# A graph network with mixtures of experts: rows of the projections made one block ahead, and the eight-expert layer computed on rows sent to their experts' tiles

## The chip, the cores and the metric

The kernel runs on one core of a Trainium2 chip. The time is that of one execution on the device, from the start to the end on that core, in microseconds (us). Lower is better.

## The reference, cut to what matters

A state x of 6250 rows by 256 (fp32) passes four layers, each added to it: a two-layer graph attention over 100,000 edges, a mixture of four experts whose gates come from a graph attention of its own, a weighted neighbour sum with a two-layer network, and a mixture of eight experts. The change is about the last one (and about the small projections in front of several). The last one, cut:

```python
xf = layernorm(x)                               # [6250, 256]
gate_scores = xf @ Wg + bg                      # [6250, 8]
_, idx = top_k(gate_scores, 2)
mf = one_hot(idx, 8).sum(axis=-2)               # two ones in each row, no weights
h = gelu(einsum('td,edh->teh', xf, W1) + b1)    # W1: [8, 256, 512]
y = einsum('teh,ehd->ted', h, W2) + b2          # W2: [8, 512, 256]
x = x + einsum('ted,te->td', y, mf)
```

So each row needs two of the eight experts, and the two outputs are added without weights.

## The kernel before

The state `pg.X` stays in SBUF as NB = 49 blocks of P = 128 rows by D = 256. The program is a list of phases, one function call each, with a barrier between them; inside a phase each engine has its own instruction list, and semaphores order them. Matrix products are fp32.

`row_stats` computes mean and 1/std of all rows. `project` (called p1 to p5) normalises each block, transposes it on PE (TensorE), copies the transposes (ACT), multiplies by a weight matrix, and then does what the caller wants: p1 and p2 (width 256) and p3 (width 16) split the attention terms on DVE (`attend`, L666 to L669 and L648) and store the row to a table in DRAM; p5 (width 8) adds the bias and keeps the score (`keep`, L834); p4 has no weights and only stores normalised rows. On DVE each loop round j does `normalise(j)` and then `post(j - 1)`, in this order:

```python
def body(j, r, g):
    normalise(j, r, g)
    ...
        post(j - 1, 1 - r, g - (1 - r))
```

PE's round j transposes block j+1 and then multiplies block j (L869, L880). So the transposes of block j+1 wait for DVE's `normalise(j+1)`, which stands behind `post(j - 1)` in DVE's list, and that waits for ACT's copy of PE's product of block j-1.

`weighted_sums` (g4) walks 844 chunks of 128 edges: POOL gathers the source rows from DRAM by an indirect DMA (L1663, ring of 16 buffers), DVE makes a one-hot matrix (L1681), PE multiplies (L1718), and DVE adds the product to the block of the accumulator whose number it reads from a table with `value_load` (L1693).

`select_experts` (w5) writes `gate8`, which is 1 for the two best experts of a row and 0 else. `experts` (e2 with E = 8; e1 with E = 4 in the second layer) then computes all experts on all rows. Seven blocks form a group. PE transposes the seven blocks (L1578), and for each expert makes the hidden values, `up`, in 16 matmuls of 448 columns with the weights stationary (L1589), and the outputs, `down`, in 28 matmuls of 256 columns (L1602):

```python
up(0)
for e in range(1, E):
    up(e)
    down(e - 1)
down(E - 1)
```

ACT copies the transposes (L1558) and applies bias and Gelu (L1566); DVE adds the output bias (L1545) and adds gate times output to X (L1548). All four wait for the weights of all experts first (`s_w`, loaded by SP in L1525 to L1529).

`sort_edges`, at the start of the program, scatters records of 16 or 32 bytes per partition with indirect DMAs by POOL (L592); these are the only scatters of the kernel before.

## Time and profile before

| | |
|---|---|
| time, median of 3 runs (lowest, highest) | 11781.88 us (11776.23, 11784.46) |
| time of the profiled execution | 11780.55 us |
| its span, first to last instruction | 11778.8 us |
| granted TensorE clock, mean (1 is 2.4 GHz) | 0.794 |
| busy share: PE, DVE, POOL, ACT | 75%, 65%, 43%, 34% |

The stages, by the time at which they lie in the span:

| stage | us from the span's start |
|---|---|
| three sorts of edges | 0 to 2095 |
| p1, attention g1 | 2095 to 3890 |
| p2, attention g2 | 3890 to 5700 |
| p3, attention g3, its gates | 5700 to 7900 |
| four experts (e1) | 7900 to 8620 |
| p4 | 8684 to 8749 |
| weighted sums (g4) | 8749 to 9848 |
| the network behind them (m4) | 9848 to 10140 |
| p5, the router | 10178 to 10292 |
| eight experts (e2) | 10306 to 11755 |
| output stored | 11756 to 11779 |

How to read it: the time of an execution is the span and some 2 us around it. The stages stand behind one another with a barrier between, so a stage that becomes shorter by some us makes the kernel shorter by as much, unless it made the next one wait. The busy shares are averages over stages with different limits. In the rows, names are given without the number of the phase: `p_y` is the y of every `project`, `e_pu` of both `experts`.

### The profile page before, as it was taken

The numbers are of one execution on the slowest core, as the hardware profiler recorded it, in microseconds if no ns is written. First come the engines' busy times: TensorE is split into PE (matmuls) and PEld (weight loads), VectorE is DVE, ScalarE is ACT, GpSimd is POOL, SyncE is SP. The second block draws the span as 40 slices with busy tenths as digits, with TensorE's granted clock in tenths as the row PEclk, the third lists the DMA queues.
The fourth block names the chain that finished last, engine by engine and source line by source line (L and its number), as shares of the span: only waits on it lengthen the run. The fifth ranks groups of instructions, "written<-read, shape, count | busy, mean of one in ns | idle before, by whom it ended". The sixth has DMA issues, their size and how long they took to land. (4 is left out here: it accounts for less than half of the span.)

```text
span 11778.8 us, 185090 instructions
## 1 busy us (share of the span) xinstructions
PE 8844.3 (75%) x51832; PEld 6455.5 (55%) x52376; DVE 7624.1 (65%) x18962; ACT 3977.4 (34%) x12347; POOL 5028.8 (43%) x4906
## 2 busy tenths in 40 slices
PE   4353189379998379998278998879957886389999
PEld 2222169267776257777257777656633334256666
DVE  7879599279998478998578888752245554522222
ACT  1506212156666156666133333322200001022221
POOL 0707426067775067776056666530017772000000
PEclk8575565589999589999578888779976657599999
DMA  0000000034346134336011112850013332010000
GB/s 27 2 6 2 8 1 3 23 94 101 100 100 82 43 90 100 100 100 88 24 14 12 12 12 12 11 23 0 0 47 105 105 105 45 0 33 0 0 0 22
DMA packets 277369, 486.03 MB, mean 41 GB/s; under 512 B 107706, under 2 KB 181279, under 8 KB 276384
## 3 DMA queue, kind: packets, MB, share of 16 engines
q0 software_dynamic: 199840, 405.52, 19.9%
q1 hardware_dynamic: 76672, 70.49, 1.8%
q8 instruction: 366, 6.00, 0.2%
q14 instruction: 491, 4.02, 0.1%
HBM read 438.40 MB, written 37.53 MB: 40 GB/s over the span
## 5 line engine op out<-in xcount | busy, mean ns | idle before, releaser
L1004 POOL DMA_INDIRECT g_g<-table_gat,g_node x1976 | 2016.5, 1021 | 812.7 <-issue 521.0
L1297 PE MATMUL g_p_o<-g_msg,g_ohf 128*128 128x260 f32 (+1 forms) x6520 | 1373.1, 351 | 218.3 <-issue 217.4
L1004 POOL DMA_INDIRECT g_g<-table_ffn,g_node x1284 | 1235.7, 962 | 649.4 <-DVE g_msg L1105 337.2
L1261 PE MATMUL g_p_mx<-g_elt,headsel 128*128 128x128 bf16 x13040 | 1397.7, 235 | 93.8 <-issue 48.3
L1261 PEld LDWEIGHTS g_p_mx<-g_elt,headsel 128*128 128x128 bf16 x13040 | 1026.0, 106 | 562.7 <-issue 227.1
L1663 POOL DMA_INDIRECT g_g<-table_gin,g_node x844 | 804.3, 953 | 1207.5 <-DVE g_lane L660 950.6
L1297 PEld LDWEIGHTS g_p_o<-g_msg,g_ohf 128*128 128x128 f32 x6520 | 1072.0, 200 | 336.9 <-issue 247.8
L1545 DVE TENSOR_TENSOR e_t<-e_pd,e_b2s 128x256 f32<-128x256 f32 x588 | 249.6, 424 | 1469.2 <-PE e_pd L1602 1469.2
L1039 DVE TENSOR_REDUCE g_tf<-g_p_mx 128x4 f32<-128x2048 f32 x494 | 1126.4, 2280 | 34.0 <-PE g_p_mx L1263 22.0
L1263 PE MATMUL g_p_mx<-negbig,g_noh 128*128 128x512 bf16 x2716 | 1133.1, 417 | 6.1 <-issue 6.1
L1589 PE MATMUL e_pu<-e_yt,e_w1s 128*128 128x448 f32 x2688 | 1051.1, 551 | 6.6 <-ACT e_yt L1558 6.6
L1602 PE MATMUL e_pd<-e_w2s,e_hid 128*128 128x256 f32 x4704 | 1026.7, 379 | 0.0
L1718 PE MATMUL g_p_o<-g_g,g_oh 128*128 128x256 f32 x1688 | 865.6, 626 | 214.5 <-issue 114.9
L1274 PEld LDWEIGHTS g_p_g<-g_tab,g_oht 128*128 128x128 f32 x6520 | 868.4, 199 | 259.0 <-DVE g_tab L1082 238.1
L1218 ACT ACTIVATE g_msg<-g_g,g_msg 128x64 f32<-128x64 f32 x3952 | 988.9, 332 | 8.1 <-DVE g_msg L1098 8.1
L1602 PEld LDWEIGHTS e_pd<-e_w2s,e_hid 128*128 128x128 f32 x4704 | 894.8, 190 | 142.9 <-issue 26.0
L1274 PE MATMUL g_p_g<-g_tab,g_oht 128*128 128x8 f32 x6520 | 835.4, 255 | 157.0 <-DVE g_tab L1082 156.9
L1188 ACT ACTIVATE g_oht<-g_p_t 128x512 f32<-128x512 bf16 x815 | 486.8, 597 | 1380.5 <-PE g_p_t L1251 1378.8
L1566 ACT ACTIVATE e_hid<-e_pu,e_b1s 128x448 f32<-128x448 f32 x672 | 425.6, 633 | 1285.2 <-PE e_pu L1589 1245.7
L1589 PEld LDWEIGHTS e_pu<-e_yt,e_w1s 128*128 128x128 f32 x2688 | 522.3, 195 | 503.9 <-issue 488.8
L1718 PEld LDWEIGHTS g_p_o<-g_g,g_oh 128*128 128x128 f32 x1688 | 391.4, 283 | 688.3 <-DVE g_oh L1681 539.5
L1039 DVE TENSOR_REDUCE g_tm<-g_p_mx 128x4 f32<-128x1024 f32 x642 | 753.0, 1214 | 13.8 <-PE g_p_mx L1263 12.8
(473 smaller groups left out, 14507.9 us busy)
## 6 DMA issues: line engine op xcount, KB each, us to landing
g_g<-table_gat,g_node POOLq DMA_INDIRECT x1976
g_g<-table_ffn,g_node POOLq DMA_INDIRECT x1284, 2.7
g_g<-table_gin,g_node POOLq DMA_INDIRECT x844, 2.7
table_gat<-p_tb SPq DMA_DIRECT2D x98, 135.0 KB, 1.9
hidden_rows<-h SPq DMA_DIRECT2D x7, 896.0 KB, 4.0
h_again<-hidden_rows SPq DMA_DIRECT2D x7, 896.0 KB, 10.9
table_gin<-p_y SPq DMA_DIRECT2D x49, 128.0 KB, 1.7
X<-in_x SPq DMA_DIRECT2D x1, 6144.0 KB
```

Source lines behind the costliest of these rows:

```text
L1004: eng.indirect_dma_start(out=gath[i % NG][:, t, :], out_offset=None, in_=table, in_offset=bass.IndirectOffsetOnAxis(ap=node[:, i, t:t + 1] ...
L1039: eng.tensor_reduce(out, p_mx[:, TP * half:TP * (half + 1), :, :].rearrange("p t h e -> p h t e"), AX.XY, ALU.max).then_inc(s_mr, 1)
L1188: eng.activation(oht[r % 4][:, :, :], p_t[:, :, 0:P], ACT.Copy, bias=1.0, scale=-1.0)
L1218: last = eng.activation(msg[r % 2][:, t, h, 0:dh], gath[r][:, t, h * dh:(h + 1) * dh], ACT.Copy, scale=msg[r % 2][:, t, h, dh:W])
L1261: eng.matmul(p_mx[:, t, h, :], pg.headsel[:, h, :], elt[r % 2][:, t, :], start=(h == 0), stop=False, skip_group_check=True)
L1263: last = eng.matmul(p_mx[:, t, :, :], noh[r % 4][:, t, :], pg.negbig[:, :, :], start=False, stop=True, skip_group_check=True)
L1274: x = eng.matmul(p_g[:, t, 0:2 * HEADS], oht[r % 4][:, t, :], tab[r % 2][:, :, :], start=True, stop=True)
L1297: x = eng.matmul(p_o[r % 2][:, 0:HEADS * W], ohf[r % 4][:, t, :], msg[r % 2][:, t, :, :], start=(t == 0), stop=(t == T - 1))
L1589: last = eng.matmul(pu[u % 4][:, 0:HALF], w1s[:, e, k, f * P:(f + 1) * P], yt[:, k, half * HALF:(half + 1) * HALF], start=(k == 0), stop=( ...
L1602: last = eng.matmul(pd[u % 2][:, 0:D], hid[e % 2][:, f, j * P:(j + 1) * P], w2s[:, e, f, :], start=(f == 0), stop=(f == FC - 1))
L1663: eng.indirect_dma_start(out=gath[c % NG][:, :], out_offset=None, in_=table, in_offset=bass.IndirectOffsetOnAxis(ap=node[:, c:c + 1], axis ...
L1718: eng.matmul(p_o[c % NO][:, 0:D], oh[c % NO][:, :], gath[c % NG][:, :], start=True, stop=True).then_inc(s_o, 1)
```

## The change

Four edits are made.

1. In `project`, where there are weights (p1, p2, p3, p5), `normalise(0)` comes ahead of the loop, and round j normalises block j+1 into the other buffer.
2. A buffer `rows_in` in DRAM for 106 tiles of 128 rows (13.9 MB) is filled with zeros during `weighted_sums`: POOL sets a tile of zeros, SP stores it 16 times behind its loads of the records.
3. The call of `experts` with E = 8 becomes `chosen_experts`. From `gate8` it counts rows per expert (two matmuls and a chain on DVE) and gives each row a place in a tile of each of its two experts, `place`, and each tile an owner, `owneri`. DVE normalises the 49 blocks, and POOL scatters each to its two places in `rows_in` (98 indirect DMAs). When all have landed, SP loads the NX = 2 * 49 + 8 = 106 tiles in turn. Each tile is transposed, multiplied with its owner's W1 (read at an address that `value_load` gives), biased on DVE, put through Gelu on ACT, transposed, multiplied with W2, biased, and stored to `rows_out`. When all are stored, POOL gathers each block's two outputs (98 indirect DMAs) and DVE adds them to X.
4. `experts` with E = 4 stays as it is.

The diff, cut to its core:

```diff
@@ project, on DVE
+            if w is not None:
+                normalise(0, 0, 0)
             def body(j, r, g):
-                normalise(j, r, g)
+                if w is None:
+                    normalise(j, r, g)
+                elif not isinstance(j, int) or j + 1 < NB:
+                    normalise(j + 1, 1 - r, g + r)
@@ weighted_sums
+    ZC = (2 * NB + 8) * D // 16
+            eng.wait_ge(s_ze, 1)                                   # SP
+            parts = cleared.rearrange("(p r) d -> p (r d)", p=P)
+            for k in range(16):
+                eng.dma_start(parts[:, k * ZC:(k + 1) * ZC], zero[:, :]).then_inc(s_cl, 16)
+            eng.wait_ge(s_cl, 256)
+            eng.memset(zero[:, :], 0.0).then_inc(s_ze, 1)          # POOL, ahead of the gathers
@@ build
-            experts(pg, "e2_", 8, ..., gate)
+            chosen_experts(pg, "e2_", 8, ..., gate, rows_in, rows_out)
@@ chosen_experts (new): F = 512, NX = 2 * NB + E, RING = 8, RL = 6
+        # SP: loads of w1s, w2s, b1s, b2s, then
+            for r in range(RING):
+                eng.wait_ge(s_sc[r], 32 * uses(NB, RING, r))
+            for t in range(NX):
+                wait(eng, s_ty, t - RL + 1)
+                eng.dma_start(yin[t % RL][:, :], rows_in[t * P:(t + 1) * P, :]).then_inc(s_ld[t % RL], 16)
+                if t >= RL - 1:
+                    store(t - RL + 1)
+        # POOL
+            eng.wait_ge(s_pos, 2)
+            for j in range(NB):
+                r = j % RING
+                eng.wait_ge(s_y, j + 1)
+                for k in range(2):
+                    eng.indirect_dma_start(out=rows_in, out_offset=...place[:, j, k:k + 1]...,
+                                           in_=y[r][:, :], ..., bounds_check=NX * P - 1,
+                                           oob_is_err=False).then_inc(s_sc[r], 16)
+            for r in range(RL):
+                eng.wait_ge(s_st[r], 16 * uses(NX, RL, r))
+            for i in range(2 * NB):
+                r = i % RING
+                wait(eng, s_x, i - RING + 1)
+                eng.indirect_dma_start(out=y[r][:, :], in_=rows_out, in_offset=...place...).then_inc(s_ga[r], 16)
+        # DVE: chain of 19 operations on counts and places, then
+            for j in range(NB):
+                wait(eng, s_sc[j % RING], 32 * (j // RING))
+                normalised(eng, pg, y[j % RING][:, :], pg.X, j).then_inc(s_y, 1)
+            for i in range(NX + 2):
+                if i < NX:
+                    hidden_bias(i)      # value_load of the owner; wait s_up; hb = pu + b1s[owner]
+                if i >= 2:
+                    output_bias(i - 2)  # value_load of the owner; wait s_dn; ob = pd + b2s[owner]
+            for i in range(2 * NB):
+                eng.wait_ge(s_ga[i % RING], 16 * (i // RING + 1))
+                eng.tensor_tensor(x, x, y[r][:, :], ALU.add).then_inc(s_x, 1)
+        # ACT, round i: copy of tile i-1's hidden transposes, of tile i+1's row transposes, Gelu of tile i
+        # PE
+            for i in range(NX + 2):
+                if i < NX:
+                    up(i)                # value_load, then 2 matmuls of 512 columns
+                if 1 <= i <= NX:
+                    transpose_hidden(i - 1)   # 4
+                if i + 1 < NX:
+                    transpose_rows(i + 1)     # 2
+                if i >= 2:
+                    down(i - 2)          # value_load, then 4 matmuls of 256 columns
```

What stands in the engines' lists. DVE's list at the start of the first projection, before; `p1_tb0` and `p1_tb1` are the two row buffers of the table, `p1_pf` PE's products:

```order
L719 TENSOR_SCALAR p1_y<-X,mean,rstd 128x256 x2
L666 CAST p1_tb0<-p1_tb0 128x4
L667 TENSOR_TENSOR p1_rest<-p1_tb0 128x4
L668 CAST p1_tb0<-p1_rest 128x4
L669 TENSOR_TENSOR p1_tb0<-p1_rest,p1_tb0 128x4
L648 TENSOR_SCALAR erp<-p1_pf0 128x8
L719 TENSOR_SCALAR p1_y<-X,mean,rstd 128x256
```

and with the change:

```order
L719 TENSOR_SCALAR p1_y<-X,mean,rstd 128x256 x3
L666 CAST p1_tb0<-p1_tb0 128x4
L667 TENSOR_TENSOR p1_rest<-p1_tb0 128x4
L668 CAST p1_tb0<-p1_rest 128x4
L669 TENSOR_TENSOR p1_tb0<-p1_rest,p1_tb0 128x4
L648 TENSOR_SCALAR erp<-p1_pf0 128x8
L719 TENSOR_SCALAR p1_y<-X,mean,rstd 128x256
```

One more L719 (a normalise) stands ahead of the first group of small operations; from there on the lists read alike, but each L719 is that of a block one later.

PE's list inside the eight experts before, the end of one expert's `up` and the beginning of `down`:

```order
L1589 MATMUL e2_pu3<-e2_yt,e2_w1s 128x448
L1589 MATMUL e2_pu2<-e2_yt,e2_w1s 128x448
L1589 MATMUL e2_pu3<-e2_yt,e2_w1s 128x448
L1602 MATMUL e2_pd0<-e2_w2s,e2_hid0 128x256 x4
L1602 MATMUL e2_pd1<-e2_w2s,e2_hid0 128x256 x4
```

and with the change, one round of the tile loop (`owneri` is the table of owners, `pu`, `ph`, `py`, `pd` are the PSUM tiles of up, hidden transposes, row transposes and down):

```order
L1829 TENSOR_LOAD e2_owneri
L1829 ISA x2
L1843 ISA
L1843 MATMUL e2_pu0<-e2_w1s,e2_yt0 128x512
L1843 ISA
L1843 MATMUL e2_pu0<-e2_w1s,e2_yt0 128x512
L1852 MATMUL e2_ph1<-ident,e2_hid1 128x128 x4
L1835 MATMUL e2_py1<-ident,e2_yin5 128x128 x2
L1829 TENSOR_LOAD e2_owneri
L1829 ISA x2
L1860 ISA
L1860 MATMUL e2_pd0<-e2_w2s,e2_ht0 128x256
```

What was a long run of matmuls with fixed addresses is now two, four (transposes), two (transposes) and four matmuls, each of the six real ones behind a register instruction (ISA), and a register load (TENSOR_LOAD) ahead of up and of down.

ACT's list at the start of the tile loop with the change; before, each group of seven blocks had a load ahead of its copies and another ahead of its Gelus:

```order
L1804 ACTIVATE e2_yt0<-e2_py0 128x256
L1804 ACTIVATE e2_yt1<-e2_py1 128x256
L1820 ACT_TABLE_LOAD
L1820 ACTIVATE e2_hid0<-e2_hb0 128x512
L1809 ACTIVATE e2_ht0<-e2_ph0 128x512
L1804 ACTIVATE e2_yt0<-e2_py0 128x256
L1820 ACTIVATE e2_hid1<-e2_hb1 128x512
L1809 ACTIVATE e2_ht1<-e2_ph1 128x512
```

One table load stands there, ahead of the first Gelu, and none behind it; copies and Gelus then alternate for all 106 tiles.

## Rows read from the trace of the kernel before

**Rows 1.** Busy time by stage: window, length, busy us of each engine, PEclk, DMA share, GB/s

```profile
2124.50:2368.70 244.20, 122.74 (x294) 73.35 (x294) 60.83 (x295) 37.89 (x98) 0.00 (x0) 0.50 0.08 27
3920.50:4156.30 235.80, 121.59 (x294) 72.75 (x294) 55.00 (x295) 37.89 (x98) 0.00 (x0) 0.51 0.08 28
5749.10:5931.50 182.40, 68.00 (x294) 61.00 (x294) 60.91 (x295) 28.10 (x98) 0.00 (x0) 0.50 0.03 4
10178.20:10291.80 113.60, 66.15 (x294) 61.07 (x294) 28.04 (x98) 18.77 (x49) 0.00 (x0) 0.50 0.00 0
10306.20:11754.60 1448.40, 1392.28 (x5026) 956.57 (x5026) 375.35 (x833) 320.07 (x511) 0.00 (x0) 0.97 0.02 7
8800.00:9700.00 900.00, 729.84 (x1430) 331.19 (x1431) 492.21 (x1430) 0.00 (x0) 682.04 (x716) 0.62 0.36 105
```

**Rows 2.** Chain that ended last, in the experts' stage: start, length, work

```profile
10326.30 10.50 DMA e_b2s<-in_L_ffn_b
...
11705.22 12.09 PE e_pd L1602 x56
11717.30 12.03 PE e_pu L1589 x32
```

**Rows 3.** Timeline of one block of the first projection: start, length, engine, line, [idle before]

```profile
2164.30 0.41 DVE L719 TENSOR_SCALAR p_y<-X,mean,rstd 128x256 f32 x1 [0.28 <-DVE erp L648]
...
2164.77 0.69 PE L869 MATMUL p_pt<-ident,p_y 128*128 128x128 f32 x2 [2.40 <-DVE p_y L719]
...
2165.25 2.02 PE L880 MATMUL p_pf<-p_wt,p_yt 128*128 128x272 f32 x4
...
2167.39 0.39 ACT L898 ACTIVATE p_tb<-p_pf 128x264 f32<-128x264 f32 x1 [1.51 <-PE p_pf L880]
2167.90 0.17 DVE L666 CAST p_tb<-p_tb 128x4 bf16<-128x4 f32 x1 [3.19 <-ACT p_tb L898]
...
2168.82 0.17 DVE L648 TENSOR_SCALAR erp<-p_pf 128x8 f32 x1 [0.15 <-DVE p_tb L669]
2169.56 0.41 DVE L719 TENSOR_SCALAR p_y<-X,mean,rstd 128x256 f32 x1 [0.57 <-DVE erp L648]
```

**Rows 4.** Timeline of the weighted sums, one chunk on DVE

```profile
9511.03 0.34 DVE L1681 TENSOR_SCALAR g_oh<-count,g_lane,g_wgt 128x128 f32<-128x128 f32 x1
9511.56 0.42 DVE L1693 TENSOR_TENSOR acc_gin<-acc_gin,g_p_o 128x256 f32 x1 [0.19 <-PE g_p_o L1718]
```

**Rows 5.** POOL's indirect transfers: gathers, one sort's scatters by line, its quiet end

```profile
8771.13 0.95 POOL L1663 DMA_INDIRECT g_g<-table_gin,g_node  x1 [950.62 <-DVE g_lane L660]
8772.39 0.95 POOL L1663 DMA_INDIRECT g_g<-table_gin,g_node  x1 [0.30 <-issue]
...
L592 POOL DMA_INDIRECT records_src<-ss_code,ss_dest x221: 975/1460/2012, 1649.4 to 2082.1; - x111
...
2080.83 0.97 POOL L592 DMA_INDIRECT records_src<-ss_code,ss_dest  x1 [0.30 <-issue]
2082.11 0.97 POOL L592 DMA_INDIRECT records_src<-ss_code,ss_dest  x1 [0.30 <-issue]
```

**Rows 6.** DMA issues: queue, count, KB each, median us from issue to landing

```profile
table_gat<-p_tb SPq DMA_DIRECT2D x98, 135.0 KB, 1.9
...
e_w2s<-in_L_ffn_W SPq DMA_DIRECT2D x1, 4096.0 KB, 25.8
...
records_src<-ss_code,ss_dest POOLq DMA_INDIRECT x221, 2.6
```

**Rows 7.** Timeline of the choice of experts, one DVE operation

```profile
10293.75 0.52 DVE L1472 TENSOR_TENSOR w_tmp<-score 128x343 f32<-128x343 f32 x1
```

**Rows 8.** Expert stages by line: durations in ns min/median/max, first and last start

```profile
L1578 PEld LDWEIGHTS e_pt<-ident,e_y x196: 137/182/232, 7915.4 to 11556.4; 128*128 128x128 f32 x196
...
L1558 ACT ACT_TABLE_LOAD  x14: 1283/1283/1283, 7914.7 to 11526.7; - x14
...
L1566 ACT ACTIVATE e_hid<-e_pu,e_b1s x672: 633/633/635, 7925.2 to 11729.4; 128x448 f32<-128x448 f32 x168
```

More of the change, by code:

```diff
@@ L1616, in weighted_sums @@
+def weighted_sums(pg, tag, ncol, table, rec_dram, bmap_dram, acc, cleared):
     nc = pg.nc
@@ L1633, in weighted_sums @@
         p_o = [pg.ps(ctx, tag + f"p_o{r}", [P, 512]) for r in range(NO)]
+        zero = pg.sb(ctx, tag + "zero", [P, ZC])
+        s_ze = pg.sem(ctx, tag + "zeros_ready")
+        s_cl = pg.sem(ctx, tag + "rows_cleared")
         s_rec = pg.sem(ctx, tag + "records_loaded")
@@ L1890, in build @@
                 for k, n in (("dst", NCH_MAIN), ("ffn", NCH_FFN), ("src", NCOL))}
+        rows_in, rows_out = (dram(k, ((2 * NB + 8) * P, D), F32) for k in ("expert_rows_in", "expert_rows_out"))
         constants(pg)
@@ L1938, in build @@
             project(pg, "p4_", pg.X, True, None, D, table)
-            weighted_sums(pg, "g4_", NCOL, table, rec["src"], bmap["src"], acc)
+            weighted_sums(pg, "g4_", NCOL, table, rec["src"], bmap["src"], acc, rows_in)
             isomorphism_mlp(pg, "m4_", acc, ins["L1_gnn_W1"], ins["L1_gnn_b1"], ins["L1_gnn_W2"], ins["L1_gnn_b2"],
@@ L1949, in build @@
             select_experts(pg, "w5_", score, gate, 8)
-            experts(pg, "e2_", 8, ins["L1_ffn_W1"], ins["L1_ffn_b1"], ins["L1_ffn_W2"], ins["L1_ffn_b2"], gate)
+            chosen_experts(pg, "e2_", 8, ins["L1_ffn_W1"], ins["L1_ffn_b1"], ins["L1_ffn_W2"], ins["L1_ffn_b2"], gate,
+                           rows_in, rows_out)
         store_output(pg)
```

201 lines of the change are left out of this document (200 added, 1 removed).

## The prediction, made before the changed kernel was run

> **What bounds the kernel now.** I read the page first (its shares are in the table above: no engine is busy all the time), so the kernel is a row of stages with different limits, and each edit is priced in its own stage. Then I read the busy time by stage, the chain that ended last, and the timelines of the places that the diff touches.
>
> The last stage, the eight experts, runs from 10306.2 to 11754.6, 1448.4 us; PE is busy for 1392 of them and PE's granted clock is 0.97 [rows 1]. The chain [rows 2] says the same: first 31 us in which everything waits for the weights (the last lands at 10336.8), then PE alone, "up" pieces of 12.03 us for 32 records and "down" pieces of 12.09 us for 56. One matmul of fp32 leaves two records. So a 448-column matmul costs 0.752 us, 1.68 ns a column, and a 256-column one 0.432 us. This stage is bound by TensorE's work, at the upper of its two levels (2.4 GHz), and less work there is less time, until another engine becomes the limit.
>
> The four projections with weights are another thing. Their granted clock is 0.50, the lower level (1.2 GHz), and no engine is busy for more than about 60% [rows 1]. One block of the first one [rows 3] shows a ring: DVE normalises (0.41), PE transposes and then runs the matmuls of the block before (2164.77 to 2167.27, 2.5 us), ACT copies, DVE does five small operations (2167.90 to 2168.99), and only then normalises the next block, at 2169.56. PE waits 2.40 us for such a row (the idle time in brackets). 49 blocks in 244.2 us are 4.98 each. Work is serial because the next normalise stands behind the small operations.
>
> **The change, part by part.**
>
> *Rows made ahead (L719 in four projections).* In the two attention projections, the gate's and the router's, block j+1 is normalised before the small operations of block j-1. y for the next transposes is then ready while PE is still in its matmuls. What remains is the largest of: PE at the low clock 2.5 us a block; DVE 0.41 + 1.09 + some 0.43 of loop gaps = 1.93; the ring over two blocks, matmul end, ACT copy, small operations, normalise, transposes, matmul (about 4.7 for two, 2.35 each); and the store, which must land before its buffer is reused (about 4 us for two blocks, with 1.9 to land [rows 6]). I take 2.35 for the first, 2.3 for the second (its copy is 0.29), 2.05 for the third (32 columns, so PE needs 1.4 and DVE leads) and 1.4 for the router's (PE 1.35, DVE about 1.0). With 3 us of start each: 244 to 118, 236 to 116, 182 to 103, 114 to 72. That is **-367 us**. Bounds: the DVE figures (1.95, 1.85, 1.95, 1.3) give -421; a quarter us of new gaps (2.7, 2.7, 2.4, 1.7) gives -311.
>
> *Zeroing 13.9 MB during the weighted sums.* 16 stores of 868 KB go out behind the record loads. The first gather starts only at 8771.1 [rows 5], 22 us into the stage; two 4 MB weight loads, one behind the other, landed in 25.8 us [rows 6], so 13.9 MB are about 45 us of transfer. Some 25 us of it lie beside gathers, which POOL issues every 1.26 us and which fill a ring of 16 (20 us of cover). I take **+10 us**, bounds 0 and +45 (nothing hidden).
>
> *The last stage, before its tile loop.* New: two 392-column matmuls at the low clock, about 3 us; 19 chained DVE operations, of which most have 392 elements (a 343-element one costs 0.52 [rows 7]), one scan, two of 848 elements: about 13.5 us. **16.5 us.** The weights (11 MB) load behind this and the scatters, so the wait of 31 us is gone; without that cover it would come back. Then 98 scatters on POOL. The nearest rows are the sort's scatters: 1.28 us apart when DVE is quiet (0.97 busy, 0.30 between), while over the whole sort of that list their median is 1.46 and the longest 2.01 [rows 5]. DVE has only 49 normalises of 0.41 here, so I take the quiet ones. 98 x 1.28 and a little = **127 us** (bounds 124, as the gathers, and 172, at the median with its 0.30 between). Landing takes 2.6 [rows 6], then the tile loads by SP land, 2 more, and hand-overs: **7 us**.
>
> *The tile loop.* 106 tiles, always, of 128 rows. PE per tile: up, two matmuls of 512 columns, 2 x 0.86 = 1.72; down, four of 256, 1.73; six transposes at about 0.19, the spacing of the weight loads (182 ns median [rows 8]), 1.14. Sum 4.59. ACT has three operations, 0.39 for a copy of some 256 [rows 3] and twice at most 0.70 for 512, by the 0.633 of 448 [rows 8], 1.8 in all; DVE has 0.42 for 256 [rows 4] and 0.69 for 512; both are far below PE. SP only issues two transfers. The gelu of a tile is ready 2.3 us after its up, and is wanted only after down and the next up, 3.4 us later; the copied transposes for the next up are ready while down runs. So PE stays fed and I expect the clock of before. New on PE are two register loads per tile and a register instruction ahead of each of six matmuls, with no row of PE like it. The nearest are DVE's loads of the block number in the weighted sums: between the end of the one-hot (9511.37) and the start of the addition whose address the load gives (9511.56) lie 0.19 us [rows 4], so such a load costs 0.2 at most beside a running operation. I add 0.3 per tile: 4.9 x 106 = **519 us**. Lower bound 4.4 (transposes faster, nothing exposed), 466; upper bound 6.5, if every one of the 12 fp32 weight loads of the matmuls stands bare behind its register instruction (12 x 0.15), 689. First and last tiles **6 us**.
>
> The Trainium skill (DMA: Bandwidth & Descriptors, "Latency and other measured facts") puts the floor of a tensor_load near 600 ns. By that rule two of them on PE would add 1.2 us a tile, an estimate of 127 us over the loop; the DVE rows disagree as far as a load hidden behind another operation can show it.
>
> *Table loads.* ScalarE now alternates Copy and Gelu; before, each round of both paid two loads of 1.28 us (28 in all; half of them in [rows 8]). The rows of ScalarE in the section on the change have one load, ahead of the first Gelu, so nothing is added. If each tile paid two, ACT would need 1.8 + 2.6 = 4.4 us, still below PE. The Trainium skill (ScalarE: Activation LUTs, "Table sets: the hidden batching unit") says the same thing as that single load: copy is in every set.
>
> *Gathering back.* POOL waits for all stores, then 98 gathers 1.26 us apart [rows 5], 0.42 of DVE each beside them: **123.5 us**, and 5 for the two hand-overs. Nothing lies beside this stretch or beside the scatters: PE is idle for some 275 us that did not exist before. That is the price of the change.
>
> Sum of the stage: 16.5 + 127 + 7 + 519 + 6 + 123.5 + 5 = 804, against 1448: **-644 us**. The output store is as before.
>
> Total against the profiled execution's own 11780.6 (span 11778.8, 1.3 below the median of the runs): 11780.6 - 367 + 10 - 644 = **10780 us**, 8.5% less.
>
> **Rivals.**
> 1. *PE's loop has bubbles*: register loads and bare weight loads make a tile 6.0 to 6.5 us. For it: no row shows PE with register operands. Against: a matmul of 0.43 or 0.86 us leaves the sequencer time. Price at 6.5: +170, 10950 us. The skill's 600 ns would land here. 19%.
> 2. *PE's clock stays at the lower level in the loop.* In the weighted sums PE has pauses each 1.26 us and is granted 0.62 [rows 1]. There the columns cost double: about 9.2 a tile, +456, 11236 us. Against: the pauses there are half of the time, here a tenth. 5%.
> 3. *Rows ahead bring half or less*, because the store's landing or the ring over two blocks holds: +180, 10960 us. 8%.
> 4. *Scatters slowed by the weight loads or by their 1 KB rows* to 3 us each: +170, 10950 us. The gathers move as many bytes at 1.26, the rows of the sort's scatters have 16 or 32 bytes. 4%.
> 5. *Slower than before*: each of the 196 indirect transfers would have to be waited for singly, in a chain of issue, DRAM and hand-over. It decides from 6.4 us apiece (1000 us of gain / 196 = 5.1 above 1.27). A lone one takes 1.3 + 2.6 = 3.9, and rings of eight blocks stand against it. At 8 us: 12100 us. 3%.
> 6. *It doesn't do what it says* (gain of the experts eaten, total within 0.2%): 1%.
>
> **How the numbers follow.** The forecast's own case, 60%: 10780, with its bounds partly spent 10660 to 10900. The range must leave no more than 2 in 10 out: up to the upper ends of rivals 1, 3 and 4, **10650 to 10990**. About 0.2% (24 us) is what a measurement of this kernel can tell from no change. Faster by more than that: 60 + 19 + 5 + 8 + 4 = 96%; same 1%; slower 3%.
>
> **What would show it.** The last stage about 804 us long; POOL's scatters 1.28 apart and gathers 1.26; between them 106 tiles at 4.9 us with PE over 90% busy and a granted clock near 1; one table load; L719 in the first projection followed by small operations of two blocks before and blocks 2.35 us apart; the weighted sums no more than 10 us longer. Wrong would make it: a tile above 6 us, a clock near 0.5 in the loop, projection blocks above 3 us, or indirect transfers above 2 us.

## The result, and the profile after

| | before | after |
|---|---|---|
| time, median (lowest, highest) | 11783.17 us (11776.23, 11797.35), 4 runs | 10658.51 us (10656.33, 10660.05), 4 runs |
| span of the profiled execution | 11778.8 us | 10658.1 us |
| granted TensorE clock, mean | 0.794 | 0.789 |

The ratio is 0.9044, with a 95% interval of 0.9028 to 0.906: 9.6% less time. 10780 was forecast, with a range of 10650 to 10990. The time lies in the range, 121.5 us below the forecast and only 8 above the lower end. That distance is the subject of what follows.

The stages of the kernel after, as in [rows 1]: p1, p2, p3, p5; the whole last stage; its four parts (places, scatters and first tile, tile loop, gathers and what follows them). Columns: window, its length, busy us of PE, PE's weight loads, DVE, ACT, POOL (operations), granted clock, share of the DMA engines, GB/s.

```profile
2123.20:2229.90 106.70, 71.06 (x294) 44.01 (x294) 58.55 (x293) 37.88 (x98) 0.00 (x0) 0.97 0.18 62
3780.50:3885.40 104.90, 71.41 (x294) 44.77 (x294) 53.17 (x296) 36.78 (x98) 0.00 (x0) 0.96 0.18 63
5479.40:5579.70 100.30, 67.88 (x294) 61.03 (x294) 58.75 (x295) 28.20 (x98) 0.00 (x0) 0.50 0.05 7
9835.90:9899.50 63.60, 61.71 (x294) 59.15 (x294) 28.09 (x98) 18.82 (x49) 0.00 (x0) 0.50 0.00 0
9912.00:10634.00 722.00, 440.82 (x1912) 307.98 (x1912) 191.83 (x383) 148.94 (x319) 189.88 (x197) 0.80 0.28 91
9912.00:9927.80 15.80, 2.95 (x4) 1.18 (x4) 11.72 (x28) 0.00 (x0) 0.23 (x1) 0.50 0.81 292
9927.80:10058.30 130.50, 0.66 (x2) 0.29 (x2) 20.11 (x46) 0.38 (x1) 96.06 (x98) 0.50 0.43 156
10058.30:10497.50 439.20, 437.21 (x1906) 306.51 (x1906) 118.33 (x212) 148.56 (x318) 0.00 (x0) 1.00 0.21 63
10497.50:10634.00 136.50, 0.00 (x0) 0.00 (x0) 41.68 (x98) 0.00 (x0) 93.59 (x98) 0.52 0.33 95
```

The four projections fell from 776.0 us to 375.5, 400.5 less. PE's clock is now at the upper level in the first two (0.97, 0.96); before it was 0.50 in all four [rows 1]. In the other two it still is, though PE is busy for 68% and 97% of their time. The loop of tiles takes 439.2 us, with PE busy for 437.2 of them at the full clock. Scatters and gathers take 130.5 and 136.5 us, in which PE stands still.

One tile in the timeline of the kernel after (start, length, engine, line, and in brackets the idle time before it and what ended it):

```profile
10250.94 1.88 PE L1843 MATMUL e_pu<-e_w1s,e_yt 128*128 x4
...
10252.66 0.60 PE L1852 MATMUL e_ph<-ident,e_hid 128*128 128x128 f32 x4
...
10252.97 0.69 DVE L1776 TENSOR_TENSOR e_hb<-e_pu,e_b1s 128x512 f32<-128x512 f32 x1 [1.29 <-PE e_pu L1843]
...
10253.10 0.38 PE L1835 MATMUL e_py<-ident,e_yin 128*128 128x128 f32 x2
...
10253.30 0.60 ACT L1809 ACTIVATE e_ht<-e_ph 128x512 f32<-128x512 f32 x1 [2.71 <-PE e_ph L1852]
10253.32 1.89 PE L1860 MATMUL e_pd<-e_w2s,e_ht 128*128 x8
...
10255.05 1.88 PE L1843 MATMUL e_pu<-e_w1s,e_yt 128*128 x4
```

From one up (L1843) to the next are 4.11 us: two matmuls of 512 columns take 1.72 (10250.94 to 10252.66), the six transposes 0.66 (to 10253.32), four matmuls of 256 columns 1.73 (to 10255.05). Nothing is left for the register loads. DVE and ACT wait for PE in every tile; PE waited for ACT four times in the whole loop, 2.7 us in all, and never for DVE.

The indirect transfers, by line (L1721 scatters, L1729 gathers: ns min/median/max, first and last start), what DVE waited for ahead of its normalise, and the table load of ScalarE:

```profile
L1721 POOL DMA_INDIRECT expert_rows_in<-e_y,e_place x98: 979/979/1021, 9927.8 to 10052.5; - x98
...
  DVE e_y L719: 86.9, 41
...
L1729 POOL DMA_INDIRECT e_y<-expert_rows_out,e_place x98: 949/953/1133, 10500.2 to 10622.4; - x98
...
L1820 ACT ACT_TABLE_LOAD  x1: 1283/1283/1283, 10062.6 to 10062.6; - x1
```

The 98 scatters start from 9927.8 to 10052.5, 1.286 apart, the 98 gathers from 10500.2 to 10622.4, 1.260 apart. DVE waited 86.9 us in all for a buffer whose scatter had not landed (the weights still coming in raise a landing from 2.4 to at most 8.4 us), but POOL, which has eight blocks of cover, hardly waited for DVE. One table load is left in the stage.

### The profile page after: what moved, and what is told of

It reads as the page before. It is cut to its first block and busy times, and to the rows that moved or that the text cites. A ratio compares the mean times of both kernels' runs of the same rounds, so it can differ in the third digit from the quotient of the medians.

```text
span 10658.1 us, 179626 instructions
## 1 busy us (share of the span) xinstructions
PE 7804.6 (73%) x48718; PEld 5753.7 (54%) x49262; DVE 7434.4 (70%) x18509; ACT 3807.2 (36%) x12155; POOL 5228.8 (49%) x5104
## 3 DMA queue, kind: packets, MB, share of 16 engines
q8 instruction: 381, 6.24, 0.2%
## 5 line engine op out<-in xcount | busy, mean ns | idle before, releaser
L1968 DVE TENSOR_TENSOR acc_gin<-acc_gin,g_p_o 128x256 f32 x844 | 355.5, 421 | 497.4 <-PE g_p_o L1993 484.2
L1033 DVE TENSOR_TENSOR g_noh<-count,g_lane 128x512 bf16<-128x512 f32 x815 | 563.7, 693 | 3.9 <-issue 3.8
L1123 DVE SCALAR_TENSOR_TENSOR acc<-acc,g_corr,g_p_o 128x65 f32 x1976 | 542.5, 278 | 24.5 <-PE g_p_o L1303 20.5
L1097 DVE TENSOR_TENSOR g_z<-g_p_g,g_g 128x32 f32<-128x32 f32 x815 | 156.2, 192 | 577.6 <-PE g_p_g L1280 576.6
L1202 ACT ACTIVATE g_ohf<-g_noh 128x512 f32<-128x512 bf16 x815 | 499.3, 613 | 0.7 <-issue 0.3
L875 PE MATMUL p_pt<-ident,p_y 128*128 128x128 f32 x392 | 110.4, 377 | 510.6 <-DVE p_y L719 386.9
```

The source lines that it names most:

```text
L1033: eng.tensor_tensor(noh[r % 4][:, :, :], pg.count[:, :].unsqueeze(1).broadcast_to([P, T, P]), lo.unsqueeze(2).broadcast_to([P, T, P]), ALU ...
L1123: last = eng.scalar_tensor_tensor(out=a, in0=a, scalar=corr[r % 4][:, h:h + 1], in1=p_o[r % 2][:, h * W:(h + 1) * W], op0=ALU.mult, op1=AL ...
L1202: eng.activation(ohf[r % 4][:, :, :], noh[r % 4][:, :, :], ACT.Copy, bias=1.0, scale=-1.0)\
```

## Where the 1120.7 us of the two profiled spans lie

The projections give 400.5. The last stage, to the issue of the output store, ran from 10306.2 to 11755.9 before and from 9913.9 to 10635.2 after: 1449.7 against 721.3, 728.4 less. Against both stands the network behind the weighted sums (m4), about 8 us longer though no edit touches it. The rest is about a microsecond: the zeroing moved the first gather from 22.05 us into the weighted sums to 22.07, the 844 gathers are issued within 1060.4 us as before (1060.3), and first to last work there is some 1 us longer (1100.0 against 1099.0).

## Experiments

Changes are shown against the kernel named. Times of other versions are medians; the kernel before ran on the same chip beside each of them (11783.5 to 11790.4).

**The two parts apart.** Against the kernel before, one with only this edit in `project`:

```diff
+            if w is not None:
+                normalise(0, 0, 0)
...
-                normalise(j, r, g)
+                if w is None:
+                    normalise(j, r, g)
+                elif not isinstance(j, int) or j + 1 < NB:
+                    normalise(j + 1, 1 - r, g + r)
```

> The kernel before with one part of the change alone: in the projections the next block is normalised ahead of the small operations of the last one; experts and weighted sums as before. Theory (the two parts are independent): the four projections shorten by the 400.5 us of the full change (776.0 to 375.5) and nothing else moves, so 11783 - 400 = 11383 us, and the first projection again reaches TensorE's upper clock (granted 0.97 after, 0.50 before). The multilayer perceptron behind the weighted sums, which took 168.7 us before and 177.1 after, stays at 168.7, as the weighted sums ahead of it have no zeroing stores here. Rival: the extra 8.4 us of it come with earlier stages or from execution to execution; then it is near 177 here too and the total 11391.

Measured: 11390.0 us, ratio 0.966 (0.9644 to 0.9677), 400 us less than the kernel before beside it. In its profile m4's normalises run over 189.4 us, not 180.9:

```profile
L719 DVE TENSOR_SCALAR m_y<-X,mean,rstd x49: 395/405/415, 9518.9 to 9708.3; 128x256 f32 x46, 128x256 f32<-128x256 f32 x3
```

And the other part alone (the kernel after without the edit above):

> The other part alone: chosen experts and zeroing, projections as before. Theory: the last stage with its tail gives the 728 us of the full change, the zeroing costs about 1 us, and the multilayer perceptron behind the zeroed weighted sums is 8 us longer: 11783 - 728 + 8 + 1 = 11064 us. Rival for the perceptron: it stays at 168.7 and the total is 11056. If the parts hindered or helped each other, the two gains would not add up to the 1124.7 us of the change.

Measured: 11052.7 us, ratio 0.9376 (0.936 to 0.9392), 738 less. m4's normalises took 185.4 us. The gains, 3.40% and 6.24%, add up to 9.64%; the whole change gave 9.56%. So the two parts are independent, as the forecast had them. My theory of m4 falls: it is longer in the version without zeroing too, so the zeroing is not what makes it so.

**What a tile is made of.** Against the kernel after, TensorE and VectorE without the register loads. The tile's owner is then a fixed number and not the one computed, so some tiles meet the weights of another expert; operations and shapes stay the same:

```diff
-                return eng.value_load(owneri[0:1, t:t + 1], min_val=0, max_val=E - 1)
+                return t * E // NX
```

> The changed kernel, but TensorE and VectorE take a tile's expert from a number fixed in the program (tile x 8 / 106) in place of a register loaded from the computed list; the operations are the same in number and shape, and the computation differs in which expert some tiles meet. Theory: the two register loads a tile and the register instructions ahead of the matmuls run ahead in the sequencer and cost nothing, as 4.10 us is already two times 0.86, four times 0.43 and 0.65 for the transposes: the loop stays at 439 us and the tile at 4.10. Rival 1, my forecast's term: they cost 0.3 a tile and the arithmetic is cheaper than its rows: 3.80 us a tile, 407 us. Rival 2, the floor of 0.6 us a load: 2.9 us a tile.

Measured: 10650.5 us. PE's rows in the loop:

```profile
10243.19 1.88 PE L1843 MATMUL e_pu<-e_w1s,e_yt 128*128 128x512 f32 x4
10244.91 0.60 PE L1852 MATMUL e_ph<-ident,e_hid 128*128 128x128 f32 x4
...
10245.57 1.89 PE L1860 MATMUL e_pd<-e_w2s,e_ht 128*128 128x256 f32 x8
```

The tile's rows have the same lengths and distances (1.72 from up to the transposes, 0.66, then down); the loop's first and last up are 432.3 us apart, against 431.8. The registers cost nothing that a tile shows. (The 8 us less of the total lie in m4, whose normalises took 180.9 us here.) So my term of 0.3 a tile was wrong, and rival 2 of this run, 0.6 us a load, was too. The trace of the kernel after also has the loads themselves, on the queue of TensorE's instructions:

```profile
L1829 PEldq TENSOR_LOAD <-e_owneri x212: 295/301/492, 10057.1 to 10493.6; - x106
```

A load takes 0.30 us, and it runs ahead. Of the tile shown above, the load for down starts at 10250.8 and its register instructions end by 10252.0, while down starts on PE at 10253.32. The load for the next up starts at 10252.0, 3.0 us before that up (10255.05).

Then the other term, by more of it:

```diff
-                for f in range(FC):
+                for f in [*range(FC), *range(FC)]:
                     last = eng.transpose(ph[t % 2][:, f, :], hid[t % 2][:, f * P:(f + 1) * P], pg.ident[:, :])
```

> The changed kernel with each of the four transposes of the hidden rows made twice (into the same place), 106 x 4 more. Theory: TensorE's stream bounds the loop and a transpose in it costs 0.107 us, so a tile goes from 4.10 to 4.53 and the loop from 439 to about 485 us, the total to about 10704. Rival 1: they cost the 0.19 that I had taken from the spacing of the weight loads: 4.86 a tile, 520 us, total 10739. Rival 2: the loop is bound by the round of TensorE, ScalarE and VectorE and the transposes fill a gap: 4.10, no change.

Measured: 10705.7 us, 47 more than the kernel after.

```profile
10242.92 1.88 PE L1843 MATMUL e_pu<-e_w1s,e_yt 128*128 x4
10244.64 1.04 PE L1852 MATMUL e_ph<-ident,e_hid 128*128 128x128 f32 x8
...
10245.73 1.89 PE L1860 MATMUL e_pd<-e_w2s,e_ht 128*128 x8
10247.46 1.88 PE L1843 MATMUL e_pu<-e_w1s,e_yt 128*128 x4
```

4.54 us a tile: four more transposes cost 0.44, 0.109 each. This shows two things at once, that PE's stream is the bound of the loop (what was added to it was paid in full) and that a transpose in it costs 0.11 us, not the 0.19 that I had taken from the weight loads [rows 8].

**What bounds the projections now.** In the kernel after, two blocks of p1 on DVE and ACT. Behind them stands how long ACT's copy of the products (L904) waited for the store in that stage, and how long DVE stood still there, behind its own small operations and for ACT's copy (us in total, times, and for DVE the longest):

```profile
2177.48 0.41 DVE L719 TENSOR_SCALAR p_y<-X,mean,rstd 128x256 f32 x1 [0.28 <-DVE erp L648]
...
2179.88 0.39 ACT L904 ACTIVATE p_tb<-p_pf 128x264 f32<-128x264 f32 x1 [1.07 <-DMA table_gat<-p_tb]
2180.07 0.41 DVE L719 TENSOR_SCALAR p_y<-X,mean,rstd 128x256 f32 x1 [0.64 <-DVE erp L648]
2180.40 0.17 DVE L666 CAST p_tb<-p_tb 128x4 bf16<-128x4 f32 x1
...
2181.76 0.41 DVE L719 TENSOR_SCALAR p_y<-X,mean,rstd 128x256 f32 x1 [0.28 <-DVE erp L648]
...
2182.10 0.39 ACT L904 ACTIVATE p_tb<-p_pf 128x264 f32<-128x264 f32 x1 [0.71 <-PE p_pf L886]
...
2182.62 0.17 DVE L666 CAST p_tb<-p_tb 128x4 bf16<-128x4 f32 x1 [0.44 <-ACT p_tb L904]
...
  DMA table_gat<-p_tb: 17.7, 22
...
DVE p_y L719 <- DVE erp L648: 20.1, 44, 0.7
...
DVE p_tb L666 <- ACT p_tb L904: 16.0, 27, 2.7
```

Two normalises of the same kind of block lie 4.28 us apart, and 22 of the 49 copies wait for the store of two blocks before to land. That alone does not make the store the bound: the copy at 2179.88 waited 1.07 us for it, and DVE's next small operation followed its normalise at 2180.40 without a pause. Against the kernel after, four buffers for those rows (everything else stays at two):

```diff
-        tb = [pg.sb(ctx, tag + f"tb{r}", [P, row]) for r in range(2)]
+        RB = 4 if w is not None else 2
+        tb = [pg.sb(ctx, tag + f"tb{r}", [P, row]) for r in range(RB)]
...
-            rolled(eng, NB, 2, body, lead=2)
+            rolled(eng, NB, RB, body, lead=2)
```

> The changed kernel with four in place of two buffers for the rows that the projections store. Theory: with rows made ahead, the copy of a block's products waits for the store of two blocks before to land (ScalarE waits 1.07 and 0.71 us for it in the first projection); with four buffers that wait is gone and a block goes from 2.18 to DVE's own 1.93 to 2.0 us: first two projections 106.7 and 104.9 to about 97 each, total about -17 us to 10641. Rival: the wait for the store is only as long as another chain (small operations, normalise, transposes, matmul) allows; then a block stays at 2.18 and the total at 10658. The router's projection (1.30 us a block, TensorE busy 61.7 of 63.6 us) moves in neither case.

Measured: 10627.9 us (10618.0 to 10631.0), 31 less than the kernel after. In p1 of this version, what ACT's copy waited for and DVE's two pauses; then, for p3 of the kernel after, the copy's wait for the store:

```profile
  PE p_pf L887: 31.1, 49
...
DVE p_y L719 <- DVE erp L648: 14.7, 40, 0.7
DVE p_tb L666 <- ACT p_tb L905: 12.6, 26, 2.7
...
ACT p_tb L904 <- DMA table_ffn<-p_tb: 1.3, 1, 1.3
```

The wait for the store is gone, p1's window went from 106.7 us to 98.7, and a block takes 1.94 (first to last store of p1), which is the 1.93 that the forecast had worked out for DVE. The other projections became shorter too, by first to last block: p2 from 99.7 to 87.7 us, p3 from 96.1 to 87.5, the router's from 60.7 to 58.1. In all four it is 32 us. The router's projection stores no rows, and I had expected it not to move.

The edit has two halves that this run does not part: four buffers, and loops of DVE and ACT that go through four blocks in a turn in place of two. The rows say that the second half did most. In p3 only one copy had waited for the store, for 1.3 us, and yet p3 is 8.6 us shorter. DVE's pause ahead of a normalise is 0.64 us at a turn of its loop and 0.28 elsewhere in p1, and there are half as many turns. From the kernel after to this version these pauses fell from 20.1 to 14.7 us in p1, 17.3 to 9.8 in p2 and 22.0 to 15.5 in p3, 19.4 in all; DVE's waits for ACT's copy fell by 3.4, 4.1 and 2.2. What the store's landing can have cost lies in the smaller of the two: of the 22 copies that waited for it in p1, DVE stood still behind only 4, for 2.9 us. So by the rows all three follow DVE's own list, with the turns of its loop and its waits for the copy; a run with four buffers and the old turns, which would part the halves, was not made.

**The end of the kernel.** After the last addition (10625.20, 0.43 long) the store of the output is issued only 9.6 us later; before, 1.3 us. The drain of POOL's queue, then the last gather, the last addition and the store:

```profile
L96 POOLq DRAIN  x2: 34/8158/16282, 10616.2 to 10635.2; - x2
...
10622.37 0.95 POOL L1729 DMA_INDIRECT e_y<-expert_rows_out,e_place  x1 [0.30 <-issue]
...
10625.20 0.43 DVE L1796 TENSOR_TENSOR X<-X,e_y 128x256 f32<-128x256 f32 x1 [0.95 <-DMA e_y<-expert_rows_out,e_place]
10635.20 0.39 SPq L2150 DMA_DIRECT2D out<-X  x1
```

The longer of the two drains is counted from 10616.2 and ends at 10632.5, 9.2 us after the last gather's issue has ended (10623.3); 29 clears of semaphores follow, from 10632.7 to 10634.8. Against the kernel after, POOL waits first until its gathers have landed:

```diff
+            for r in range(RING):
+                eng.wait_ge(s_ga[r], 16 * uses(2 * NB, RING, r))
```

> The changed kernel, in which GpSimd also waits for its last eight gathers to land before it leaves the stage. After the change, 9.6 us lie between the last addition and the issue of the output store (1.3 us before it): GpSimd's drain ends 7 us after the last gather has landed, and clears of the semaphores follow. Theory: the drain is long because gathers are outstanding when it starts (behind the scatters, all waited for, it took 1.44 us); then it shrinks to about 1.5 us and the store is issued some 4 us after the last addition, the total falls by about 6 us to 10652. Rival: the drain's length does not hang on what is outstanding but on the number of indirect transfers before it; then it begins later and nothing is won, or a microsecond lost.

Measured: 10655.5 us. Its drains, last addition and store:

```profile
L96 POOLq DRAIN  x2: 34/4617/9200, 10618.4 to 10630.2; - x2
...
10618.22 0.43 DVE L1798 TENSOR_TENSOR X<-X,e_y 128x256 f32<-128x256 f32 x1 [0.91 <-DMA e_y<-expert_rows_out,e_place]
10630.28 0.39 SPq L2152 DMA_DIRECT2D out<-X  x1
```

The drain now starts at 10618.4 with nothing outstanding and still takes 9.2 us; from the last addition to the store are now 11.6 us. The theory falls: the drain is not a wait for the landing of gathers, and does not shrink when nothing is left to land. What it does in that time is not shown. (The total is lower by 3 us although the end is 2 us longer: in the profile m4's normalises took 181.1 us, 8.2 less.) The number of transfers alone does not set it either: behind the 221 scatters of the last sort [rows 5] the drain took 1.44 us. Why, no run here tells.

**A version that goes further.** The 136.5 us of the gathers are mostly POOL's time to issue 98 transfers, while the DMA engines are busy for a third (0.33) and PE not at all. In the loop POOL is free. So each row is sent with its node's number and its first place as two more columns, and the outputs of a tile go back by a scatter in the loop, to one plane for a node's first expert and one for its second:

```diff
+                c.do(eng.tensor_tensor(second[:, :], yin[r][:, D + 1:D + 2], slot[:, t:t + 1], ALU.not_equal))
+                eng.scalar_tensor_tensor(out=target[r][:, :], in0=second[:, :], scalar=float(NPAD),
+                                         in1=yin[r][:, D:D + 1], op0=ALU.mult, op1=ALU.add).then_inc(s_ix, 1)
...
+            for t in range(NX):
+                eng.wait_ge(s_ob, t + 1)
+                eng.indirect_dma_start(out=rows_out, out_offset=bass.IndirectOffsetOnAxis(ap=target[t % RL][:, 0:1], axis=0),
+                                       in_=ob[t % RL][:, :], in_offset=None, bounds_check=2 * NPAD - 1,
+                                       oob_is_err=False).then_inc(s_st[t % RL], 16)
...
-                eng.indirect_dma_start(out=y[r][:, :], out_offset=None, in_=rows_out,
+                eng.dma_start(back(c), rows_out[first:first + 7 * P, :].rearrange("(j p) d -> p j d", p=P))\
+                    .then_inc(s_bk[c % 8], 16)
```

> A version beyond the change: each row is sent with its own number and its first place as two more columns (258 in place of 256), and each tile's outputs are scattered by GpSimd, during the tile loop, to two planes in the order of the nodes (rows that pad a tile carry a number out of bounds and are skipped). The 98 gathers behind the loop become 14 plain loads of 0.9 MB. Theory: a scatter of 1.0 to 2.0 us hides under a tile of 4.10 us, so the loop stays at 439 us; behind it 12.8 MB at the 292 GB/s of the weight loads take 44 us, with landing and last addition 51, where gathers, drain and clears took 136.5: 10658 - 85 = about 10573 us. Rival 1: GpSimd or the DMA queues pace the loop (above 4.3 us a tile), +20 us or more. Rival 2: the plain loads run at 200 GB/s: 64 us, 10593.

Measured: 10566.6 us (10562.0 to 10567.6), ratio 0.8963 (0.8949 to 0.8978), 92 less than the kernel after. A scatter of the loop, then the first plain loads (SP), the last addition, the store:

```profile
10459.22 0.98 POOL L1740 DMA_INDIRECT expert_rows_out<-e_ob,e_target  x1 [3.12 <-DVE e_ob L1804]
...
10498.33 4.58 SPq L1719 DMA_DIRECT2D e_w1s<-expert_rows_out  x4
...
10537.81 2.03 DVE L1816 TENSOR_TENSOR X<-X,e_w2s 128x1792 f32<-128x1792 f32 x1 [0.55 <-DMA e_w2s<-expert_rows_out]
10542.95 0.38 SPq L2174 DMA_DIRECT2D out<-X  x1
```

The scatters are 4.10 us apart (the next is at 10463.32), so they follow the tiles and don't hold them. A load of 0.92 MB comes every 2.64 us (the spacing of the additions, 10503.61, 10506.25 and on), 348 GB/s; from the first load to the last addition are 41.5 us, and POOL's drain lies beside them (it ends at 10506.2, 9.1 us after the last scatter's issue). The estimate of 292 GB/s, from the stretch of the weight loads, was too low.

Then the output stored by sevenths, on ACT's queue, as soon as a seventh's two additions are done (`pg.X[:, g * 7:g * 7 + n, :]` after `s_x` reaches `2 * g + 2`), in place of the stage behind:

> The version in which tiles are scattered back, and besides each seventh of the output is stored as soon as its two additions are done, in place of one store behind the stage. Theory: the DMA engines are the limit at the end: 12.8 MB in and 6.4 MB out at the 348 GB/s of the plain loads (0.92 MB each 2.64 us) take 55 us from the first load at 10498.3, against 41.5 + 3.1 + 22.9 = 67.5 in the version with the store behind: 10566 - 9, with landing and clears, about 10557. Rival 1: loads and stores together move less than 300 GB/s, 65 us, no gain. Rival 2: reads and writes overlap better than one stream of reads: 20 us less, 10546.

Measured: 10567.9 us (10555.8 to 10574.2), no difference that these runs can tell.

```profile
10504.83 4.57 SPq L1720 DMA_DIRECT2D e_w1s<-expert_rows_out  x4
...
10514.85 42.30 ACTq L1846 DMA_DIRECT2D out<-X  x7
...
10526.04 2.02 DVE L1817 TENSOR_TENSOR X<-X,e_w2s 128x1792 f32<-128x1792 f32 x1 [2.55 <-DMA e_w2s<-expert_rows_out]
```

From the first load (10504.83) to the end of the span (10566.3) are 61.5 us, against 67.6 (10498.33 to 10565.9) in the version before: 6 us are won there, less than the 9 expected. Additions now wait up to 2.7 us for loads (0.6 before), while stores are under way too. The spans are equal because the stages ahead were 6.5 us later in this execution, as they vary.

Last, these with the four buffers:

> Both measured improvements together: four buffers for the stored rows of the projections, and tiles scattered back with plain loads behind the loop. Theory: they lie in different stages and add up: 32 us less in the four projections (by the profile with four buffers: 93.3, 87.9, 87.5 and 58.1 us from the first to the last block, against 102.0, 99.7, 96.1 and 60.7), so 10566 - 32 = 10534 us. Rival: the total moves by some 8 us more or less with the multilayer perceptron behind the weighted sums, whose first to last normalise took 180.9 or 189.2 us in profiles that differ in nothing near it: 10526 to 10542.

Measured: 10537.2 us (10527.9 to 10548.2), ratio 0.8943 (0.8931 to 0.8955).

> As the one before, and the output stored by sevenths as the additions are done. Theory: the stretch from the first plain load to the end is 61.5 us in place of 67.6 (measured in the profiles of the two versions without the four buffers), so 6 us less: 10528 us. Rival: the timed runs of these two versions were the same (10567.9 and 10566.6), because something else in the stored version costs as much; then 10534.

Measured: 10535.8 us (10528.9 to 10541.7), ratio 0.894 (0.8928 to 0.8952). The best version is thus 10.6% below the kernel before and 123 us below the change. Whether the store by sevenths helps the total is open. By the profiles its stretch, from the first load to the end, is 5.5 us shorter here too (62.5 against 68.0), while m4's normalises took 189.0 us in this profile and 180.8 in the other; the timed runs differ by 1.4 us with the ranges overlapping.

## Why the forecast came out as it did

- **What bounds the kernel**: right. Less work for TensorE in the last stage was less time, until the loop's 439 us with PE busy for 99.5% of them.
- **Rows made ahead**: 400.5 in place of 367, inside the bounds (311 to 421). The terms p1 118, p2 116, p3 103, p5 72 measured 106.7, 104.9, 100.3 and 63.6. The step that was off is the choice of the longest in p1 and p2. The forecast took the ring over two blocks, 2.35 us a block; its own rule, the largest of the four, would have given PE at the low clock with 2.5, so the nearer number is in part luck. In both stages the clock rose to the upper level and PE was busy for only 71 us of 107 and 105. What held, by the rows, was DVE's list: 2.12 us a block in p1 from first to last, against the forecast's 1.93, which had no waits for ACT's copy in it (16.0 us in the stage). The store's landing, listed at 4 us for two blocks, is at most a small part of the 4.28 measured. In p3 DVE leads, as forecast. In the router's projection PE at the low clock is the whole time, 61.7 of 63.6 us, as forecast.
- **Zeroing**: +10 forecast, about +1 measured. The bound of nothing was the truth: the first gather did not move. The first product did come later, 8.0 us behind the first gather in place of 2.9, and the ring of gathers made up for it. The zeros also went faster than the forecast had it: the DMA engines moved 387 to 420 GB/s from 8400 to 8436.
- **Places**: 14 in place of 16.5. **Scatters** with landing and first load: 130.5 in place of 134 (1.28 each, as taken from the quiet rows; rival 4 with 3 us each is out).
- **Tile loop**: this is the term that was mis-sized, and it makes 86 of the 121.5 us. Forecast 519 + 6, measured 439.2, even below the lower bound of 466. The four parts of it: up 1.72 and down 1.73 were right to the hundredth. Transposes were 0.66 in place of 1.14, and the double transposes price one at 0.109. The 182 ns of [rows 8] came from the start of each group, where TensorE had waited for DVE. The window just behind its 46 us wait in the kernel before shows the lower clock there (0.50), and the transposes of the six later groups lie in stretches with 0.50 to 0.75, while the loop that I priced with it runs at the upper:

```profile
10336.80:10341.00 4.20, 2.76 (x11) 1.66 (x12) 2.39 (x6) 2.81 (x5) 0.00 (x0) 0.50 0.00 0
```

  That is one part. The other is that the length of a weight load is not the step from one to the next: in the version with double transposes, at the upper clock, a load lasts 0.141 us (median) and a further transpose costs 0.109. Register loads were 0 in place of 0.3, shown by the version without them. The lower bound failed for this cause too: it took part of one saving, and both came in full.
- **Clock in the loop**: 1.00, rival 2 did not come. No bubbles, so rival 1 did not come either. The Trainium skill (DMA: Bandwidth & Descriptors, "Latency and other measured facts") puts the floor of a tensor_load near 600 ns, by which, as an estimate, the loop would have been 127 us longer. Here the measurement decides against it twice: the loads of the owner took 0.30 us (median of 212, L1829), and in the tile shown they run 2.5 and 3.0 us ahead of the matmuls that need them, so that two of them a tile are not seen in PE's stream.
- **Table loads**: one, as read from ScalarE's order, where before each round had two [rows 8]. The rule of the Trainium skill (ScalarE: Activation LUTs, "Table sets: the hidden batching unit") that copy is in every set agrees with that single load of 1.28 us among 318 operations.
- **Gathering back**: 123.5 + 5 forecast, 136.5 measured to the store. The gathers are 1.260 apart as taken; what was missing is POOL's drain of 9.2 us and 29 clears behind it. "The output store is as before" was thus wrong by 8 us.
- **m4**: not in the forecast, +8 in this profile. PE's granted clock in two stretches of 20 us, columns as above; the stage's first normalise is at 9507.1:

```profile
9520.00:9540.00 20.00, 15.80 (x53) 11.79 (x51) 7.96 (x20) 3.42 (x10) 0.00 (x0) 0.51 0.00 0
9540.00:9560.00 20.00, 13.11 (x73) 10.12 (x73) 9.93 (x26) 5.68 (x17) 0.00 (x0) 1.00 0.00 0
```

The clock rises only near 9540. Before, the stage's first normalise was at 9857.8 and the clock was 1.00 from 9870 on. The twelve profiles of this case, none with an edit in this stage, fall into three groups: where the clock rose some 9 us behind the first normalise, the 49 normalises took 180.8 to 181.1 us (five profiles, the kernel before among them); at some 21 us, 185.2 and 185.4 (two); at some 32 us, 189.0 to 189.4 (five, the kernel after among them). What decides when the clock rises, these runs don't settle.

Summed: last stage 84 below the forecast, projections 33.5, zeroing 9, against m4's 8 above, and some 3 us between executions. The rivals of less gain and of a slower kernel had no part in the result.

## What to carry to other kernels

Price a small operation by its own kind in a busy stream: a row taken where the engine had just stood still has the lower clock in it, and here was almost double the price in the loop. When a ring is opened at one place, list every other bound of the stage with its period and take the longest; here it was VectorE's own list with the pause at each turn of its loop, and four buffers with loops of four blocks gave 32 us. A wait that is long and frequent on one engine need not bound the stage: look whether the next engine stood still behind it. Where an engine only issues transfers behind a loop in which it was idle, send them from within the loop: 98 gathers of 1.26 us each went from 136 us in the open to 42 us of plain loads.

## What the runs showed of the hardware

- An indirect transfer of 128 rows of 1 KB costs POOL 0.98 us for a scatter and 0.95 for a gather, plus 0.30 to the next, the same as the sort's scatters of 16 or 32 bytes a row [rows 5]: it is paid by the transfer, not by the byte.
- POOL's drain ended 9.2 us after the last of 98 gathers was issued; where POOL waited first until they had landed, it still took 9.2 us. Behind 221 scatters of a sort it took 1.44.
- A register load of a number in SBUF took 0.30 us on TensorE's queue and ran, in the tile that was read, 2.5 to 3 us ahead of the matmul that used it; 212 of them added nothing to a stream in which PE was busy for 99.5% of the time.
- Plain loads of 0.92 MB, one behind another on one queue, ran at 348 GB/s; with stores beside them loads and stores took 61.5 us for 19.2 MB, 313 GB/s on average with the landings at both ends.
- The same stage (m4) took 181, 185 or 189 us in twelve profiles, in step with the moment at which PE's granted clock went from 0.50 to 1.00. Differences of that size between two versions of this kernel are read from their stages, not from their totals.
